# Where the decay's sums are added: GpSimd's four subtractions or the bias of ScalarE's exponentials

### What is the reference?

```python
ld = dt * -jnp.exp(A_log)
cum = jnp.cumsum(ld_c, axis=1)
cumh = cum.transpose(0, 2, 1)
diff = jnp.where(mask, cumh[:, :, :, None] - cumh[:, :, None, :], -jnp.inf)
CB = jnp.einsum('blhn,bmhn->bhlm', C_c, B_c)
M = CB * jnp.exp(diff)
Y = M @ val_ch + ...
```

### What does the change do?

The mask becomes 256 columns wide (zero behind the triangle). GpSimd adds mask and query sums in two operations a unit, one over the two 256-column tiles and one over the two 128-column tiles, and no longer reads the key's sum. ScalarE computes the exponential in four operations a unit, each in place over one tile, with the key's negated sum as the bias operand. The load of the query sums waits for GpSimd's last read of the buffer by `msk_done` in place of `dif_done`.

```diff
-        mask = sc.sb("mask", [P, P])
+        mask = sc.sb("mask", [P, SEQ])
...
-                at_least(sp, dif_done, GH * (i - 1))
+                at_least(sp, msk_done, GH * (i - 1))
...
-                    if g == 0:
-                        pool.wait_ge(cumT_done, CPS * (q * BLK // 2 // W + 1))
                 at_least(pool, mt_done, 2 * (t - 2))
-                for s in range(2):
-                    for c in range(CPS):
-                        tile = (2 * q + s) * CPS + c
-                        w = SEQ - c * P
-                        last = pool.tensor_scalar(
-                            dec[t % 3][:, s, c * SEQ:c * SEQ + w], cum[k][:, j, s * SEQ + c * P:(s + 1) * SEQ],
-                            ncumT[:, tile, g * GH + j:g * GH + j + 1], 1.0, ALU.add, ALU.mult)
-                last.then_inc(dif_done, 1)
-                pool.wait_ge(dif_done, t + 1)
-                tri = dec[t % 3][:].rearrange("p s (b l) -> p s b l", l=P)[:, :, 0:3:2, :]
-                pool.tensor_tensor(tri, tri, mask[:].unsqueeze(1).unsqueeze(1).broadcast_to([P, 2, 2, P]),
+                sums = cum[k][:, j, :].rearrange("p (s l) -> p s l", l=SEQ)
+                pool.tensor_tensor(dec[t % 3][:, :, 0:SEQ], sums, mask[:].unsqueeze(1).broadcast_to([P, 2, SEQ]), ALU.add)
+                pool.tensor_tensor(dec[t % 3][:, :, SEQ:], sums[:, :, P:], mask[:, 0:P].unsqueeze(1).broadcast_to([P, 2, P]),
                                    ALU.add).then_inc(msk_done, 1)
...
             def exponential(t):
+                i, g, q, j = place(t)
                 act.wait_ge(msk_done, t + 1)
-                act.activation(dec[t % 3][:], dec[t % 3][:], ACT.Exp).then_inc(exp_done, 1)
+                if g == 0 and j == 0:
+                    act.wait_ge(cumT_done, CPS * (q * BLK // 2 // W + 1))
+                for s in range(2):
+                    for c in range(CPS):
+                        tile = (2 * q + s) * CPS + c
+                        mine = dec[t % 3][:, s, c * SEQ:c * SEQ + SEQ - c * P]
+                        last = act.activation(mine, mine, ACT.Exp, bias=ncumT[:, tile, g * GH + j:g * GH + j + 1])
+                last.then_inc(exp_done, 1)
...
-        "mask": np.where(np.arange(P)[None, :] >= np.arange(P)[:, None], 0.0, NEG).astype(np.float32),
+        "mask": np.where(np.arange(SEQ)[None, :] >= np.arange(P)[:, None], 0.0, NEG).astype(np.float32),
```

More of the change, by code:

```diff
@@ L227, in stage_heads @@
         w_hi, w_lo = sc.sem("w_hi"), sc.sem("w_lo")
-        dif_done, msk_done, exp_done, vh_done, vp_done = (
-            sc.sem(n) for n in ("dif_done", "msk_done", "exp_done", "vh_done", "vp_done"))
+        msk_done, exp_done, vh_done, vp_done = (
+            sc.sem(n) for n in ("msk_done", "exp_done", "vh_done", "vp_done"))
         p_done, bh_done, bl_done, c_done = (sc.sem(n) for n in ("p_done", "bh_done", "bl_done", "c_done"))
```

### Where does the old version spend its time?

How to read it: one execution, slowest core, us unless ns; L and a number is a source line. 1 busy time by engine, 2 the same in 40 slices (tenths; PEclk the granted TensorE clock), 3 DMA queues, 4 the chain that set the end, 5 groups by cost and what they waited for, 6 DMA issues and landing times. The chain is left out here.

```text
span 1927.0 us, 34150 instructions
## 1 busy us (share of the span) xinstructions
PE 1826.6 (95%) x11718; PEld 1613.8 (84%) x11718; DVE 1461.2 (76%) x2462; ACT 1131.2 (59%) x2013; POOL 1389.5 (72%) x1862
## 2 busy tenths in 40 slices
PE   5879999999999999999999999997975899999998
PEld 5867888888888888888888888886974688888887
DVE  7877887887888888788788888875565477777777
ACT  5966666666666666666666666665424333433333
POOL 4877888888888888888888888884533466655665
PEclk9989999999999999999999999999987899999999
DMA  5455244334333435334334343333645311112210
GB/s 164 171 165 143 67 101 97 78 88 87 88 75 100 88 65 112 75 77 110 65 89 98 76 90 67 87 65 83 188 151 208 108 58 54 59 54 60 66 44 22
DMA packets 139518, 180.43 MB, mean 94 GB/s; under 512 B 44608, under 2 KB 84832, under 8 KB 139360
## 3 DMA queue, kind: packets, MB, share of 16 engines
q1 hardware_dynamic: 139360, 178.42, 36.1%
HBM read 135.62 MB, written 42.76 MB: 93 GB/s over the span
## 5 line engine op out<-in xcount | busy, mean ns | idle before, releaser
L437 POOL TENSOR_SCALAR hd_dec<-hd_cum,hd_cumT 128x256 f32<-128x256 f32 (+1 forms) x1024 | 422.8, 432 | 186.0 <-DVE hd_ps_dt L939 182.9
L443 POOL TENSOR_TENSOR hd_dec<-hd_dec,hd_mask 128x512 f32<-128x512 f32 x256 | 331.1, 1293 | 21.3
L781 ACT ACTIVATE hd_m_h<-hd_ps_v 128x384 fp32r<-128x384 f32 x256 | 126.0, 492 | 339.4 <-DVE hd_ps_v L939 335.8
L552 PE MATMUL hd_ps_v<-hd_bc 128*128 128x128 f32 (+1 forms) x1536 | 284.0, 262 | 2.1 <-DVE hd_m_l L947 2.0
L552 PE MATMUL hd_ps_dt<-hd_bc 128*128 128x128 f32 (+1 forms) x1536 | 283.2, 262 | 0.0
L929 DVE TENSOR_TENSOR hd_bc<-hd_ps_v,hd_bc 128x512 fp32r<-128x512 f32 x256 | 177.1, 692 | 139.9 <-ACT hd_bc L768 139.9
L552 PEld LDWEIGHTS hd_ps_v<-hd_bc 128*128 128x128 f32 x1536 | 249.3, 190 | 13.2 <-issue 3.4
L569 PE MATMUL hd_ps_v<-hd_m_h,hd_vp 128*64 128x256 f32 (+1 forms) x1024 | 257.0, 251 | 1.5 <-DVE hd_m_l L947 1.5
L1734 POOL TENSOR_TENSOR ffn_ch_f<-ffn_ch_f,ffn_wbc 128x512 f32<-128x512 f32 (+1 forms) x96 | 158.0, 1646 | 132.3 <-DVE ffn_ch_f L1803 126.3
L552 PEld LDWEIGHTS hd_ps_dt<-hd_bc 128*128 128x128 f32 x1536 | 246.8, 190 | 0.0
L567 PE MATMUL hd_ps_v<-hd_m_l,hd_vp 128*32 128x256 f32 (+1 forms) x1024 | 235.1, 251 | 0.0
(11 more groups left out here) (262 smaller groups left out, 4770.3 us busy)
## 6 DMA issues: line engine op xcount, KB each, us to landing
hd_cum<-cum_scratch SPq DMA_DIRECT2D x64, 1024.0 KB, 8.8
hd_w_raw<-w_bc SPq DMA_DIRECT2D x32, 256.0 KB, 7.6
vT_scratch<-hd_vs SPq DMA_DIRECT2D x16, 512.0 KB, 2.9
val_scratch<-hd_vtok SPq DMA_DIRECT2D x16, 512.0 KB, 2.7
hd_vst<-val_scratch SPq DMA_DIRECT2D x128, 64.0 KB, 8.2
hd_vT<-vT_scratch SPq DMA_DIRECT2D x64, 128.0 KB, 6.5
y_scratch<-hd_yst SPq DMA_DIRECT2D x128, 64.0 KB, 2.5
out_yb<-y_scratch SPq DMA_DIRECT2D x64, 128.0 KB, 2.9
```

Source lines behind the costliest of these rows:

```text
L437: last = pool.tensor_scalar(dec[t % 3][:, s, c * SEQ:c * SEQ + w], cum[k][:, j, s * SEQ + c * P:(s + 1) * SEQ], ncumT[:, tile, g * GH + j: ...
L443: pool.tensor_tensor(tri, tri, mask[:].unsqueeze(1).unsqueeze(1).broadcast_to([P, 2, 2, P]), ALU.add).then_inc(msk_done, 1)
L552: return pe.matmul(ps_c[s][:, c * SEQ:c * SEQ + SEQ - c * P], bc[t % 2][:, keys, 0, own], bc[t % 2][:, queries, 1, seen], start=c == 1 and ...
```

### How long did it take before?

| what | value |
| --- | --- |
| median time of three runs | 1928.65 us |
| time of the profiled execution | 1928.84 us |
| its span | 1927.0 us |
| granted TensorE clock, mean | 0.979 of full speed |
| busy TensorE / VectorE / ScalarE / GpSimd | 1826.6 / 1461.2 / 1131.2 / 1389.5 us |
| L437, GpSimd, key's sum added | 1024 times, mean 432 ns |
| L443, GpSimd, mask added, 128x512 | 256 times, mean 1293 ns |
| L757, ScalarE, exponential, 128x768 | 256 times, mean 838 ns |

### Faster or slower?

Change in run time: +4.8%.

The kernel after takes 2017.09 us (median of four runs, 2014.08 to 2019.38), the kernel before beside it 1926.09 us (1923.13 to 1929.76): 1.0475 times the time, 95% interval 1.0457 to 1.0493, or 91 us more. The profiled execution of the kernel after has a span of 2016.9 us and a mean granted clock of 0.98.

The account below looks back on a forecast made before the run. The prediction took TensorE, 4.62 us a unit, to bound the kernel before, with a ScalarE ring nearly as long. Exponentials add 0.53 us, slack leaves 0.28, 256 units make 72 us: 2000 us, range 1945 to 2065.

Parts of the forecast that it names:

- a ring of ScalarE and VectorE: ScalarE's evictions and exponential with VectorE's low part and product: a second ring nearly as long as TensorE's 4.62 us a unit.
- the ring's slack: ScalarE's idle wait for TensorE, 0.32 us in one unit of two, plus a little hidden: estimated at 0.25 us a unit.
- TensorE sets the pace before: Heads' loop, 300 to 600 us: TensorE busy throughout at 4.62 us a unit; GpSimd, busy 249 of 300 us, doesn't set it.
- The four exponentials take 1.27 us: ScalarE, each unit: four exponentials with bias, without scale, estimated at 1.27 us against 0.74 for one, so 0.53 us added.
- a bound of 1.55 us: ScalarE: four 128x256 activations with bias and scale, 0.45 us each, bound the four exponentials at about 1.55 us.
- The sum: Heads' loop: 0.53 us added leaves 0.28 us a unit after the slack; 256 units make 72 us.
- The other side: ScalarE: four exponentials under 0.99 us, slack takes it all, kernel stays at 1929 us; chance within 0.3% 0.10.

### Why was the prediction right?

The main cause of the measured 91 us: the exponentials lie in a ring of ScalarE and VectorE, a chain of waits that comes back to itself once a unit. ScalarE evicts a projection in two halves, with the exponentials between them; the second half releases VectorE's low part, behind it VectorE multiplies the scores, and ScalarE evicts that product before it takes the next projection. TensorE's next scores wait for the low part of the product. A round was about 0.3 us shorter than TensorE's 4.63 us a unit (the ring's slack), and the change lengthens the exponentials by 0.65 us. With the four exponentials moved behind the second eviction, out of the ring, and each as long as in the changed kernel, the kernel took 1940.7 us instead of 2017.09.

- TensorE sets the pace before, GpSimd does not. This held: with GpSimd's two new operations alone, the single exponential kept and the key's sum left out, the kernel took 1924.79 us, and the kernel before 1924.6 on the same chip.
- ScalarE, busy for only two thirds of the time, is close to the limit through a ring. This held: after the change its first eviction of a projection (L764) waits 0.2 us for TensorE in the whole kernel, where it waited 30.9 before, two units take 9.82 us instead of 9.25, and TensorE executes 7% fewer matmuls in the same 300 us.
- The four exponentials take 1.27 us from start to start, 0.53 more than one. They take 1.39, 0.65 more. This term was too small by 0.12 us: I started from activations with bias and scale, which had 0.45 us each for 256 columns and made a bound of 1.55 us, and took 0.28 us off for the scale operand, where 0.16 was right. They were no close neighbours, as they read PSUM and the exponentials SBUF; what makes the difference was not tried. Cut into four without the bias, in the kernel before, the exponential takes 1.01 us; the bias operand then adds 91 or 92 ns to each of the four, as their means show (503 against 411 ns, 394 against 303).
- The ring's slack is 0.25 us a unit. As what is left of the 0.65 us when the measured loss is taken off, it comes out at 0.65 - 0.336 = 0.31 us in the mean of all units. Only 0.16 us of the 0.25 was idle time that the trace showed (0.32 us in one unit of two); the rest was a guess, and that it came out near is luck in part. Some of it is to be seen in the trace before: in one unit of two the second eviction of the product starts 0.59 us behind the first (806.34 and 806.93 us), in the kernel after 0.41 us.
- One slack for all units was too simple, as the times from one eviction L764 to the next show (without the first twenty). The 161 ordinary intervals lose 0.30 us (4.960 us against 4.664), which makes the slack 0.35 us there. The 74 in which ScalarE also splits weights, or that are among the two behind such a one, lose 0.48 us (5.031 against 4.549), which leaves 0.17. That is why the exponential cut into four plain pieces, 0.27 us longer, costs 11 us and not nothing: in its trace these 74 take 11.2 us more in all than before, and the other 161 take no more (4.8 us less).
- The sum, 0.28 us times 256 = 72 us, has its two errors on opposite sides: 0.12 us more for the exponentials, 0.06 us more slack. What is left, 0.336 instead of 0.28, makes 86 us in the heads' loop, of 91 us between the medians.
- The other side (nearly no fixed cost, all within the slack, 1929 us) was not far for plain pieces: with the exponential cut into two of them the kernel took 1926.05 us, with four 1935.32. It was the bias operand, for the most part, that carried the change past the slack.

The Trainium skill, ScalarE: Activation LUTs, section "What ACT_TABLE_LOAD costs", states 186 ns and 0.833 ns a column for an activation with immediate scale and bias, some 93 ns more for each pointer operand, and an overlap of some 93 ns between neighbours. For the exponentials the traces agree: an estimate from these figures, 4 x (186 + 93 - 93) + 0.833 x 768, is 1.38 us for the four with bias, where the trace has 1.39, and 1.01 us for the four plain ones, where it has 1.01. For the activations with bias and scale that read PSUM such an estimate is 0.49 us from start to start, and there the trace has 0.45.

### What carries over to other kernels?

Work that leaves an engine with time to spare buys nothing by that (GpSimd's saving alone left the time as it was), and where it arrives it counts by its place in that engine's program, not by the engine's busy share: follow the wait of the receiving engine around until it comes back to itself, and compare the length of that ring with the pace of the slowest engine. Price short operations by their distance from start to start, cut and operand each for itself. If such work has to go to an engine, put it in front of a wait that the engine has anyway: here 1.39 us of exponentials, put where a wait of 1.29 us had been, cost 16 us instead of 91. Even so no kernel of this case was faster than the one before, as TensorE's own work sets its pace.

### What did the runs show of the hardware that was not expected?

A per-partition bias operand has a price of its own in a ScalarE activation: 92 ns at 256 columns and 91 ns at 128, so nearly the same at these two sizes; four of them a unit are more than the cut into four pieces itself costs (0.38 against 0.27 us). And GpSimd takes 1289 ns for adding two 128x512 operands when it writes a new tile from sums and mask, as here, and 1293 ns when it adds the mask in place, as before. So its saving of 0.96 us a unit (busy for 1389.5 us before, 1145.0 after) comes from the four operations of 432 ns that went, less the one of 755 ns that came, not from a cheaper addition.
